# A graph layer's weight scatters in four chains, and its weight items split by ScalarE and VectorE

**Profiler page.** The page is one execution under the profiler, slowest core; times in us unless marked ns, Lnnn a source line. Parts: engine busy times, 40 slices in busy tenths (PEclk is TensorE's granted clock), DMA queues, the critical chain, the costliest instruction groups (busy, mean ns, idle before and its releaser), DMA issues. The chain is left out here.

```text
span 2858.3 us, 34165 instructions
## 1 busy us (share of the span) xinstructions
PE 2219.5 (78%) x12813; PEld 2002.1 (70%) x12813; DVE 1055.6 (37%) x1403; ACT 521.1 (18%) x862; POOL 1325.9 (46%) x755
## 2 busy tenths in 40 slices
PE   4799914674497835569998888888779897499997
PEld 3699914563497834469996666666579897498897
DVE  4677511344003388541114444444440311311111
ACT  1322101122001010120003333333310103122221
POOL 1366583853326312566648888888422300021111
PEclk7799957797798956779999999999899995699999
DMA  7155626266692001123226676767361217578873
GB/s 292 50 114 118 163 11 183 45 48 133 127 138 61 15 1 37 37 102 93 56 58 220 216 222 213 225 212 223 94 235 41 98 54 267 237 225 300 302 227 53
DMA packets 255002, 396.18 MB, mean 139 GB/s; under 512 B 144935, under 2 KB 177470, under 8 KB 247874
## 3 DMA queue, kind: packets, MB, share of 16 engines
q1 hardware_dynamic: 76514, 251.84, 26.3%
q0 software_dynamic: 144016, 42.72, 12.5%
q10 hardware_dynamic: 34384, 100.45, 10.6%
HBM read 243.76 MB, written 158.87 MB: 141 GB/s over the span
## 5 line engine op out<-in xcount | busy, mean ns | idle before, releaser
L75 PE MATMUL ps<-rh,wh 128*128 128x418 f32 x1344 | 495.8, 369 | 252.0 <-POOLq L387 85.2
L76 PE MATMUL ps<-rl,wh 128*128 128x418 f32 x1344 | 480.8, 358 | 0.0
L77 PE MATMUL ps<-rh,wl 128*128 128x418 f32 x1344 | 479.7, 357 | 0.0
L210 POOL DMA_INDIRECT w_flat<-edge_weights x160 | 330.3, 2064 | 291.0 <-DMA w_flat<-edge_weights 215.4
L75 PEld LDWEIGHTS ps<-rh,wh 128*128 128x128 f32 x1344 | 260.1, 193 | 267.6 <-issue 109.1
L218 POOL DMA_INDIRECT cnt_flat<-edge_counts x160 | 327.2, 2045 | 242.0 <-DMA cnt_flat<-edge_counts 176.6
L75 PE MATMUL ps<-wh,rh 128*128 128x256 f32 x1280 | 365.4, 285 | 38.5 <-POOL rl L557 20.8
L76 PE MATMUL ps<-wl,rh 128*128 128x256 f32 x1280 | 363.7, 284 | 0.0
L77 PE MATMUL ps<-wh,rl 128*128 128x256 f32 x1280 | 363.6, 284 | 0.0
L75 PEld LDWEIGHTS ps<-wh,rh 128*128 128x128 f32 x1280 | 244.8, 191 | 40.2 <-issue 21.2
L76 PEld LDWEIGHTS ps<-rl,wh 128*128 128x128 f32 x1344 | 260.7, 194 | 9.0 <-issue 5.7
(11 more groups left out here) (297 smaller groups left out, 3557.0 us busy)
## 6 DMA issues: line engine op xcount, KB each, us to landing
raw<-moe SPq DMA_DIRECT2D x64, 512.0 KB, 5.2
moe_hi<-wh SPq DMA_DIRECT2D x64, 512.0 KB, 2.6
moe_lo<-wl SPq DMA_DIRECT2D x64, 512.0 KB, 4.1
expert_high<-moe_hi SPq DMA_DIRECT2D x16, 1376.0 KB, 16.3
expert_low<-moe_lo SPq DMA_DIRECT2D x16, 1376.0 KB, 20.6
w_flat<-wl ACTq DMA_DIRECT2D x3, 4096.0 KB, 36.3
expert_high<-moe_hi SPq DMA_DIRECT2D x8, 1536.0 KB, 25.4
expert_low<-moe_lo SPq DMA_DIRECT2D x8, 1536.0 KB, 29.5
```

The costliest lines, as they stand in the source:

```text
L75: pe.matmul(out, lh, rh, start=first, stop=False)
L76: pe.matmul(out, lh, rl, start=False, stop=False)
L77: return pe.matmul(out, ll, rh, start=False, stop=last)
L210: pool.indirect_dma_start(out=w_flat[c][:, :], out_offset=bass.IndirectOffsetOnAxis(ap=self.w_index[:, t:t + 1], axis=0), in_=self.weight[ ...
```

**Starting point.**

| | before |
|---|---|
| time, median of 3 runs | 2852.52 us (2847.81 to 2855.39) |
| the profiled execution | 2860.12 us, span 2858.3 us, mean granted clock 0.87 |
| PE busy | 2219.5 us (78%) |
| DVE busy | 1055.6 us (37%) |
| ACT busy | 521.1 us (18%) |
| POOL busy | 1325.9 us (46%) |
| DMA | 396.18 MB |

**Computes.**

```python
edge_index = jnp.stack([src, dst])                      # dst is sorted
xn = _layernorm(x, axis=-1)
# sparse linear layer: row = src, col = dst; an index of 1024 or more is outside and dropped
W = jnp.zeros((1024, 1024)).at[row, col].add(edge_weight)
gnn = xn @ W.T + bias
# linear attention, 16 heads of 64
q, k, v = split_heads(xn @ Wq), split_heads(xn @ Wk), split_heads(xn @ Wv)
q, k = elu(q) + 1.0, elu(k) + 1.0
kv = einsum('bhnd,bhne->bhde', k, v)
att = einsum('bhnd,bhde->bhne', q, kv) / z
x = x + gnn + merge_heads(att) @ Wo + bo
```

**Patch.**

- `CHAINS` goes from 3 to 4, so there are four matrices; the joins become (0,1) and (2,3) together and then (0,2).
- The matrices are zeroed by GpSimd's queue at the start of `linear_kv` instead of by ScalarE's at the end of `prepare`.
- The groups are shared out anew: 84 in `linear_kv`, 62 in `linear_out` in one row, 14 in `out0` in one row at its start.
- The splits in the last pair of `linear_kv`, in `linear_out` and in `out0` are made by ScalarE (high half) and VectorE (low half).
- The normalised rows (high plus low half) used to be put together in DRAM by a store at the end of `linear_kv` and an accumulating DMA at the start of `linear_out`. VectorE now adds them in `linear_out`, two rows in each of its first four items, and each row is stored plainly.

```diff
@@ -22,8 +22,8 @@
 ERP = ET // 2
 SET = 5
 SETS = ET // SET
-CHAINS = 3
-W_LKV, W_LOUT = 14, 6
+CHAINS = 4
+W_LKV, W_LOUT = 12, 62
 EARLY_ROWS = 3
 LATER = 1024.0
 Z_ROW = 209
@@ -218,6 +218,8 @@
                     pool.indirect_dma_start(out=cnt_flat[:, :], out_offset=bass.IndirectOffsetOnAxis(ap=self.c_index[:, t:t + 1], axis=0),
                                             in_=self.count[:, t:t + 1], in_offset=None, compute_op=ALU.add).then_inc(c_added, 16)
 
...
-                    dve.memset(zero_rows, 0.0).then_inc(zeroed, 1)
+                    dve.memset(zero_rows, 0.0)
...
-                    act.wait_ge(x_tiles_in[3], 16)
-                    act.wait_ge(zeroed, 1)
-                    for w in w_flat:
-                        act.dma_start(w[0:D * D, :].rearrange("(p r f) o -> p r (f o)", p=P, f=D),
-                                      zero_rows.rearrange("p (r f) -> p r f", r=1).broadcast_to([P, KT, D])).then_inc(w_zeroed, 16)
 
         def newton(dve, link, y, v, t):
 
...
-                    sp.dma_start(xln_s.rearrange("k p f -> p k f"), rh[:, :, 0:NT].bitcast(F32)).then_inc(rows_out, 16)
-                    sp.wait_ge(rows_out, 16)
 
                 @block.gpsimd
                 def _(pool):
...
+                    for w in w_flat:
+                        pool.dma_start(w[0:D * D, :].rearrange("(p r f) o -> p r (f o)", p=P, f=D),
+                                       zero_rows.rearrange("p (r f) -> p r f", r=1).broadcast_to([P, KT, D])).then_inc(w_zeroed, 16)
...
-                    pool.wait_ge(tiles, 90)
-                    for q in range(2):
-                        halve(16 + q, q, ITEM, SLOTS + q + 1, split)
 
                 @block.tensor
                 def _(pe):
@@ -680,7 +674,7 @@
 
                     def cast_item(h, at):
 
-                        if at in (1, 4) and 1 <= h < PAIRS - 1:
+                        if at in (1, 4) and 1 <= h:
                             n = 2 * h + 2 + (at > 1)
                             act.wait_ge(raw_in[n % 2], 16 * (n // 2 + 1))
                             act.wait_ge(tiles, TT * h + 2 * TT)
@@ -745,7 +739,7 @@
 
                     def split_item(h, at):
 
...
...
@@ -805,11 +800,25 @@
                     sp.wait_ge(zeroed, 1)
                     sp.dma_start(cnt_s[:, :, :].rearrange("j p f -> p j f"),
                                  zero_row.rearrange("p (j f) -> p j f", j=1).broadcast_to([P, TT, NT])).then_inc(c_zeroed, 16)
-                    stream_load(sp, a["l0_q"], 8, ITEM, raw_in, split, 2, then)
+                    def load(n):
+                        source, q = (a["l0_q"], n) if n < KT else (a["l0_o"], n - KT)
+                        sp.wait_ge(split, n + 1)
+                        sp.dma_start(raw[:, n % 2, :], source[q]).then_inc(raw_in[n % 2], 16)
+
+                    for q in range(2):
+                        sp.sem_inc(raw_in[q], 16)
+                    for n in range(2, KT + 2):
+                        load(n)
+                        if n - 2 < KT // 2:
+                            for k in (2 * n - 4, 2 * n - 3):
+                                sp.wait_ge(row_made, k + 1)
+                                sp.dma_start(xln_s[k], early_row(k % 2)).then_inc(row_out[k % 2], 16)
...
@@ -818,10 +827,9 @@
 
                 @block.gpsimd
                 def _(pool):
-                    pool.dma_start(xln_s.rearrange("k p f -> p k f"), rl[:, :, 0:NT].bitcast(F32), accum_op=ALU.add).then_inc(rows_joined, 16)
-                    stream_split(pool, name, 8, ITEM, raw_in, split, used, lambda i, q: i * 2 + q + 1, 2, slots=2, then=then,
-                                 beside=lambda n: ed.add_weights(pool, range(W_FROM + W_LOUT * n, W_FROM + W_LOUT * n + W_LOUT)))
-                    pool.wait_ge(rows_joined, 16)
+                    carried["next"] = 2
+                    pool.sem_inc(split, LEAD + 2)
+                    ed.add_weights(pool, range(W_FROM, W_FROM + W_LOUT))
 
                 @block.tensor
                 def _(pe):
...
@@ -879,6 +887,8 @@
                             act.wait_ge(consts_in, 32)
                             act.wait_ge(relued, n + 1)
                             act.activation(ex, ex, ACT.Exp, scale=-1.0).then_inc(exped, 1)
+                            act.wait_ge(raw_in[n % 2], 16 * (n // 2 + 2))
+                            act.copy(wh[:, n % 2, :], raw[:, n % 2, :]).then_inc(cast, 1)
                             for c in range(3):
                                 act.wait_ge(consts_in, 32)
                                 act.wait_ge(num, n * 3 + c + 1)
...
@@ -907,6 +917,15 @@
                                                      ALU.max, ALU.add).then_inc(q_in, 1)
                             dve.wait_ge(q_in, n + 1 + 1)
                             dve.sem_inc(freed, 1)
+                            dve.wait_ge(cast, n + 1)
+                            dve.tensor_tensor(wl[:, n % 2, :], raw[:, n % 2, :], wh[:, n % 2, :].bitcast(F32), ALU.subtract)\
+                               .then_inc(split, 1)
+                            if n < KT // 2:
+                                for k in (2 * n, 2 * n + 1):
+                                    if k >= 2:
+                                        dve.wait_ge(row_out[k % 2], 16 * (k // 2))
+                                    dve.tensor_tensor(early_row(k % 2), rh[:, k, 0:NT].bitcast(F32), rl[:, k, 0:NT].bitcast(F32), ALU.add)\
+                                       .then_inc(row_made, 1)
                             dve.wait_ge(store2[q % 2], i * 32 + (q // 2) * 16 + 16)
                             for c in range(3):
                                 zs = zt[:, (q * 3 + c) % 2, :]
...
@@ -944,8 +964,20 @@
 
                 @block.gpsimd
                 def _(pool):
-                    stream_split(pool, name, count, per, raw_in, split, used, lambda i, q: i * 4 + q + 1, 4,
-                                 then=then, beside=None if beside is None else lambda n: beside(pool, n))
+                    if split_here:
+                        stream_split(pool, name, count, per, raw_in, split, used, lambda i, q: i * 4 + q + 1, 4,
+                                     then=then, beside=None if beside is None else lambda n: beside(pool, n))
+                    else:
+                        carried["next"] = 2
+                        pool.sem_inc(split, LEAD + 2)
+                        beside(pool)
+                        pool.wait_ge(split, count + LEAD)
+                        for q in range(2):
+                            pool.wait_ge(raw_in[q], 16 * (count // 2 + 1))
+                            pool.wait_ge(used, then[2][q])
+                            pool.tensor_copy(wh[:, q, :], raw[:, q, :]).then_inc(pool_cast, 1)
+                            pool.wait_ge(pool_cast, q + 1)
+                            pool.tensor_tensor(wl[:, q, :], raw[:, q, :], wh[:, q, :].bitcast(F32), ALU.subtract).then_inc(split, 1)
 
                 if prep is not None or load is not None:
                     @block.scalar
@@ -959,6 +991,11 @@
                         if load is not None and not early_load:
                             act.wait_ge(split, 2 + LEAD)
                             load_x()
+                        if not split_here:
+                            for n in range(2, count):
+                                act.wait_ge(raw_in[n % 2], 16 * (n // 2 + 1))
+                                act.wait_ge(used, n + 1)
+                                act.copy(wh[:, n % SLOTS, :], raw[:, n % 2, :]).then_inc(cast, 1)
                         if fetch:
                             if prep is not None:
                                 act.wait_ge(ready, k_tiles)
...
+                    def split_item(n):
+                        dve.wait_ge(cast, n - 1)
+                        dve.tensor_tensor(wl[:, n % SLOTS, :], raw[:, n % 2, :], wh[:, n % SLOTS, :].bitcast(F32),
+                                          ALU.subtract).then_inc(split, 1)
+
+                    if split_here:
+                        with dve.Fori(0, count // 4) as i:
+                            for m in range(4 // parts):
+                                evict(i, m)
+                    else:
+                        split_item(2)
+                        split_item(3)
+                        for n in range(count):
+                            evict(n // 4, n % 4)
+                            if n + SLOTS < count:
+                                split_item(n + SLOTS)
 
         class FromRows:
 
@@ -2040,18 +2093,17 @@
             first = COUNTS_FROM[name]
             return lambda pool, n: held["edges"].add_counts(pool, range(first + share * n, first + share * n + share))
 
-        def last_weights(pool, n):
-            ed, first = held["edges"], 7 * W_LKV + 8 * W_LOUT
-            if n < 4:
-                ed.add_weights(pool, range(min(first + 4 * n, ET), min(first + 4 * n + 4, ET)))
-            if n in (4, 6):
-                m = n // 2 - 1
```

(54 more changed lines are left out.)

**After the run.** Faster: a run takes 3.8% less time than it did.

The new kernel takes 2745.72 us (median of 4 runs, 2743.68 to 2753.08) against 2853.95 us for the kernel before, a ratio of 0.9622 with an interval of 0.9589 to 0.9656: 108 us less. Its profiled execution took 2744.47 us, with a span of 2742.5 us.

The account below looks back on a forecast made before the run. GpSimd, not TensorE, was taken to bound the kernel up to about 860 us. Gains of 75 us (key/value), 43 (query) and 27 (projection) sum to 145, with later stages unchanged: 2707 us, range 2668 to 2762.

Parts of the forecast that it names:

- TensorE waits 85.2 us for GpSimd at the end of the key/value stage: Key/value stage: TensorE has finished and waits 85.2 us while GpSimd issues the last of its 98 scatters.
- forecast 2.65: Key/value stage: 84 scatters at about 2.65 us each, 223 us from 148.04, ending near 371 us instead of 444.
- The sum was 75 us: Key/value stage: gain of 75 us from 14 scatters fewer, a fourth chain hiding landing waits, and end splits moved elsewhere.
- The query stage: 15 us for the zeroing, 108 us for 47 groups, 68 for 15 that name only spare cells: Query stage: zeroing 15 us, 47 scatters at 2.3 us, 15 spare-cell scatters at 4.5; sum 191 against 234 us.
- 43 us: Query stage: forecast gain, 191 against 234 us, with TensorE's items hidden beneath GpSimd's row.
- The groups that name only spare cells are held by their chains: Last 29 of 160 scatters: 6.6 us each before; four chains make about 5, less beside fewer loads.
- The projection stage gains 27 us: Projection stage: scatters 70 us, joins about 65, loads and splits 20; 155 to 160 against 186, gain 27.
- 65 were put: Projection stage: two rounds of joins, about 65 us, at 24.2 us each join, two of them side by side.
- The later stages stay: Stages after the projection stage: no change in time.
- the forecast of 145 us: Whole kernel: sum of the gains in key/value stage (75), query stage (43) and projection stage (27).
- the way in which it would end slower: DMA limits spare-cell scatters, query stage 40 us longer, VectorE holds TensorE in three stages: about 2865 us; chance of slower 0.03.

**Why the time fell, and where the terms of the prediction missed.**

The measured outcome, 2745.72 us against 2853.95, has one main cause: up to the load of the scattered matrix the kernel is bound by one row of work on GpSimd, 160 scatter groups and whatever stands between them, and the change shortens that row by 131 us. The traces cut at the same three places show 97 us less up to the query stage (454.6 to 357.5), 31 less in the query stage (233.6 to 202.2) and 2 less in the projection stage (170.5 to 168.2). Of the 97, some 32 are only moved: 14 of the groups, 2.3 us each, went from the key/value stage to the query stage. Each part of the change put back alone makes these three parts longer: three chains in place of four by 43 us, the row joining by DMA by 34, the item splits on GpSimd by 25, the zeroing of the (now four) matrices on ScalarE's queue by 19. They add up to 121 of the 131 us. Against the second profile of the new kernel they add up to 139 of 135, so the parts account for the gain to within some 10 us. The new shares of the groups were not tried alone. The rest of the kernel took back 15 us in the profiled execution, by a clock that comes and goes.

Point by point:

- *TensorE waits 85.2 us for GpSimd at the end of the key/value stage, and the change removes most of that.* Right: the wait is 8.1 us. The 84 groups take 2.59 us each from 135.87 to 351.00 us, forecast 2.65, and the next stage follows within 6 us of the last. That a good part of this is the fourth chain's doing is shown: with three, the groups' landing waits in the stage are 56.7 us instead of 17.7, and the stage ends 35 us later. The sum was 75 us and the stage boundary moved by 97: 12 us are from the preparing stage (the first group starts at 135.87 us instead of 148.04), 6 from the groups, which took 217 us instead of 223, and 4 from the end of the stage without its two splits, for which the sum had only 2.
- *The sum had no term ahead of the key/value stage.* A missing term. The barrier behind the preparing stage waited for ScalarE's queue, which issued three zeroing transfers in 11.44 us; without them the layernorm's squares start at 38.28 us instead of 48.29. With four of them put back they start at 64.31 us.
- *The query stage: 15 us for the zeroing, 108 us for 47 groups, 68 for 15 that name only spare cells.* Right within 5 us: 120.5 us up to the first group of spare cells (356.83 to 477.30), then about 66. The gain is 31 and not 43 us because the stage does not end with the issue of its last scatter: 17 us lie between that and the first load of the next stage (542.9 to 559.63), and no term stood for them. They are that group's landing, as far as three traces can show it, for the program names no wait for it there. It takes 16.7 us from its issue at 540.90 to 557.6, and the next stage starts 2.0 us later. With three chains it is issued at 597.54, lands 12.3 us later, and the next stage starts another 2.0 us later, at 611.80; in the kernel before 676.35, 10.4 and, 1.4 us later, 688.17. The issue of that one group, with its time to landing at the end of the row, in the new kernel, with three chains and before, in this order:

```profile
w_flat<-edge_weights POOLq DMA_INDIRECT x1, 16.7
```

```profile
w_flat<-edge_weights POOLq DMA_INDIRECT x1, 12.3
```

```profile
w_flat<-edge_weights POOLq DMA_INDIRECT x1, 10.4
```

- *The groups that name only spare cells are held by their chains, and a fourth chain makes their steps shorter, 6.6 us to 4.5 or 5.* Right in kind, but its price was misread and the sizes came out near by luck. The stretch from 596.46 to 787.12 us of before holds 26 groups, 7.6 us apart, and not 29 at 6.6; the last 29 begin at 585.22 us:

```profile
585.22 1.98 POOL L210 DMA_INDIRECT w_flat<-edge_weights  x1 [0.30 <-issue]
```

  The 132nd to 146th group go 6.5 us apart before, 5.2 in the new kernel with three chains and 4.5 with four; the last 14 go 7.5, 6.8 and 5.4. So the fourth chain gives 28 us over the 29 groups, and part of the shortening comes from the rest of the change. The runs also say why these groups are slow. With the cells 4160 bytes apart instead of 4 the steps are 2.5 and 3.5 us, and the whole kernel takes 2664 us, 0.9306 of before. Size, queue and number of entries are the same in both, and in both each group of a chain names the same cells again, so what is left is the nearness of the addresses (neither how near they may come nor what in the memory holds them was tried, and the longer tails also move the matrices in memory). The Trainium skill (DMA: Bandwidth & Descriptors, Specifications) gives 512 B as the least for full rate and says that below it the DMA does a read-modify-write. 4-byte entries are under that size wherever they lie, and here they landed fast enough for a group each 2.3 us where their addresses were spread, so that rule alone does not account for the slow ones. The Trainium skill (DMA: Bandwidth & Descriptors, Latency and other measured facts) puts an HBM access at 0.2 us on average and 2 us at high load. The 18 groups issued between 470 and 560 us here, most of them slow, take 16.7 us (median) from issue to landing, but each has 125 entries, and no run here times a single access.
- *The projection stage gains 27 us.* Wrong: 2.4 us. The 14 scatters took 70 us as forecast (560.33 to 630.41). What failed are the terms behind them: 15.03 us until the last landed, which had no term, and 80 us for the joins (647.41 to 727.78) where 65 were put. The first two joins, side by side, take 57 us (647.41 to 704.57), no less than two in a row: with three chains both joins, one behind the other, take 54 us altogether. Eight rows are fetched beside them from 650.70 us; with the splits on GpSimd that fetch comes ahead of the joins, at 626 to 636 us, and the pair takes 45. The fourth matrix costs 26 us here and takes back part of what the fourth chain gave.
- *The later stages stay.* Their program did, but in both profiles of the new kernel they are 15 and 23 us longer, with stretches of 27 us in the feature attention at a granted clock of 0.50 under a busy PE, one and two of them at different places; over all traces such a stretch goes with about 10 us. In a second timing of the same kernel four runs took 2728 to 2732 us, near the 2727 us that the first three parts and the 2000 us of an undisturbed rest add up to. Against the forecast of 145 us the two profiled spans differ by 116: 22 us more up to the query stage, 12 less in it, 25 less in the projection stage, and 15 lost to this clock. So the sum is nearer than its terms: the gain that had no term ahead of the key/value stage covers much of the two landings and the joins that it missed.
- *VectorE, with joins and splits added, holds TensorE, and the spare-cell groups go no faster with four chains* (the way in which it would end slower). Neither: the query stage got shorter, and these are the waits of PE in it, before (452 to 688 us) and then in the new kernel (356 to 560 us):

```profile
PE ps L75 <- POOL wl L383: 53.5, 2, 39.5
PE ps L836 <- DVE tmp L906: 7.8, 3, 4.7
```

```profile
PE ps L844 <- DVE tmp L916: 8.6, 4, 4.4
PE ps L75 <- DVEq L910: 8.1, 1, 8.1
```

  The 53.5 us for GpSimd's low halves are gone, and within the stage 8.1 us for VectorE's start came in their place. But TensorE is through with it early: its last matmul starts at 519 us, and it idles 43.40 us until the first one of the projection stage, at 564.47, mostly for GpSimd's last scatters (with the spare cells apart that wait is 13.9 us).

**What to carry to other kernels.**

Where one engine's row of small DMAs sets a stage, look for everything that stands in that row (splits, accumulating transfers, zeroing, joins) before the bounding engine's own work, and weigh each chain more against the joins that it brings. Count such a row to the landing of its last transfer and not to its issue: here the two ends that were forgotten were 17 and 15 us. Scatter entries that are to be dropped should go to cells far apart: here one spacing was worth 68 us of the 728 up to the load of the matrix, half as much as the whole change there.

**What the runs showed of the hardware.**

- Accumulating 4-byte entries on neighbouring addresses: groups of 125 issued between 470 and 560 us take 16.7 us from issue to landing (median), against 5.4 us for those issued before 470 us, which also write inside the matrix; four chains give one group each 4.5 us, and at 4160 bytes distance one each 2.5 us.
- Issuing four broadcast transfers of 4 MB one behind another held ScalarE's queue for 28.64 us, three 11.44 us; GpSimd issued the same four in 3.76 us. The Trainium skill (Perfetto Trace Analysis, Summary: the profiler window per engine type) says that a DMA's row shows its issue and not the movement of data. The trace agrees: GpSimd's four rows of the same transfers land 39.1 us (median) after issue.
- Two joins of 4 MB at once took 45 to 57 us, one alone 23 to 31: side by side they cost about what they cost in a row.
- TensorE was granted half its clock for 27 us at a time amid nearly unbroken work (26.5 of 27 us busy in the first profile), none to three times in a trace, at places that differ between two executions of one program; the rest of the kernel took about 10 us more with each.
